# A state-space mixer between two expert layers: x turned in halves over two chunks, routing read ahead of the products, short DVE chains spread, the residual added by POOL

### What does this kernel compute?

```python
def _layernorm(x, axis=-1, eps=1e-05):
    m = jnp.mean(x, axis=axis, keepdims=True)
    v = jnp.var(x, axis=axis, keepdims=True)
    return (x - m) / jnp.sqrt(v + eps)
...
    def _L0_attn_ref(x, W_in, conv_w, conv_b, dt_bias, A_log, D, norm_w, W_out):
...
        zxbcdt = x @ W_in
        z = zxbcdt[..., :D_INNER]
        xBC = zxbcdt[..., D_INNER:D_INNER + CONV_DIM]
        dt = jax.nn.softplus(zxbcdt[..., -NHEADS:] + dt_bias)
        xBC = jax.nn.silu(_causal_depthwise_conv(xBC, conv_w, conv_b))
        xs = xBC[..., :D_INNER].reshape(b, l, NHEADS, HEADDIM)
        Bm = xBC[..., D_INNER:D_INNER + D_STATE]
        Cm = xBC[..., D_INNER + D_STATE:]
        A = -jnp.exp(A_log)
        decay = jnp.exp(dt * A)
...
            h = h * dec_t[:, :, None, None] + (dt_t[:, :, None] * x_t)[..., None] * B_t[:, None, None, :]
            y_t = jnp.einsum('bhpn,bn->bhp', h, C_t)
...
        y = ys.transpose(1, 0, 2, 3) + D[None, None, :, None] * xs
        y = y.reshape(b, l, D_INNER)
        y = _rms(y * jax.nn.silu(z)) * norm_w
        out = y @ W_out
        return _rms(out) + x

    def _L0_ffn_ref(x, router_w, w_gate, w_up, w_down):
...
        logits = xt @ router_w.T
        topk_vals, topk_idx = jax.lax.top_k(logits, TOP_K)
        g = jax.nn.sigmoid(topk_vals)
        g = g / (g.sum(axis=-1, keepdims=True) + 1e-10)
        out = jnp.zeros_like(xt)
        for e in range(E):
            ge = jnp.sum(jnp.where(topk_idx == e, g, jnp.zeros_like(g)), axis=-1)
            h = jax.nn.silu(xt @ w_gate[e]) * (xt @ w_up[e])
            out = out + ge[:, None] * (h @ w_down[e])
        return out.reshape(B, S, D)
    x = L0_attn_x
    x = x + 0.5 * _L0_ffn_ref(_layernorm(x, axis=-1), L0_ffn_router_w, L0_ffn_w_gate, L0_ffn_w_up, L0_ffn_w_down)
    x = x + _L0_attn_ref(_layernorm(x, axis=-1), L0_attn_W_in, L0_attn_conv_w, L0_attn_conv_b, L0_attn_dt_bias, L0_attn_A_log, L0_attn_D, L0_attn_norm_w, L0_attn_W_out)
    x = x + 0.5 * _L0_ffn_ref(_layernorm(x, axis=-1), L0_ffn_router_w, L0_ffn_w_gate, L0_ffn_w_up, L0_ffn_w_down)
    return x
```

### What was edited?

- The eight tiles of x for the sequence after next are turned in two halves, in chunks 4 and 5, and ScalarE and VectorE copy a half at a time; the first convolution group of that sequence moves into chunk 5 and waits for the first half alone.
- ScalarE's order changes: in chunk 5 the SiLU block stands right behind the copy of yT, and in chunk 6 the masks of the chunk after next stand at the end.
- The routing stages are given by two tables, later for the first four sequences. TensorE does turning, logits and counts ahead of the output projection, and VectorE reads logits and counts ahead of the state update.
- VectorE's chains (factors, softplus, choice, rows, table) are divided over neighbouring chunks.
- x + LN(x), until now an activation of ScalarE with the factor rstd + 1, becomes an addition of 512 columns on POOL.
- The rows of the second routed group are scattered in four chunks, four tiles in each, where it was two tiles in each of eight.

```diff
+            def plus(self, pool, b, h):
+                pool.wait_ge(self.s_done, 2 * b + h + 1)
+                at = CT * b + 4 * h
+                nc.gpsimd.tensor_tensor(x_sb[:, at:at + 4, :], x_sb[:, at:at + 4, :], xn_sb[:, at:at + 4, :], ALU.add
+                                        ).then_inc(self.s_plus, 1)
...
-            CONVS = [[(1, 3)], [(1, 4)], [(1, 5)], [(1, 6)], [(1, 7)], [], [(2, 0), (2, 1)], [(2, 2)]]
-            EARLY = (2, 0)
+            CONVS = [[(1, 3)], [(1, 4)], [(1, 5)], [(1, 6)], [(1, 7)], [(2, 0)], [(2, 1)], [(2, 2)]]
+            TURNS = (4, 5)
...
-            STATS, MOMENTS, NORM, TURN, LOGITS, CHOOSE, COUNTS = (6, 7), 9, 10, 11, 13, 14, 15
+            STATS = (6, 7)
+            SLOW = dict(norm=15, turn=16, logits=18, choose=19, counts=21, rows=22, table=24)
+            FAST = dict(norm=11, turn=12, logits=14, choose=15, counts=17, rows=18, table=20)
+            STAGES = [SLOW if q < BATCH // 2 else FAST for q in range(BATCH)]
             LAST_OF = {g.end // CT - 1: g for g in LAYER2}
             GROUP_OF = [g for g in LAYER2 for _ in range(g.tiles // CT)]
             KS = CT // 2
-            SEND = [CT * g.end // CT + COUNTS + 1 for g in LAYER2[0:2]]
+            SEND = [g.end + STAGES[g.end // CT - 1]["table"] for g in LAYER2[0:2]]
+            SENDS = [2, 4]
...
             def sends(t):
                 for g in LAYER2[0:2]:
-                    at = g.first + 2 * (t - SEND[g.index])
+                    n = SENDS[g.index]
+                    at = g.first + n * (t - SEND[g.index])
                     if g.first <= at < g.end:
-                        return range(at, at + 2)
+                        return range(at, min(at + n, g.end))
...
+                        if t // CT + 2 < B and t % CT in (5, 6):
+                            norms.plus(pool, t // CT + 2, t % CT - 5)
...
+                    def turn(b, h):
+                        pe.wait_ge(norms.s_done, 2 * b + h + 1)
+                        if b:
+                            pe.wait_ge(s_ce, 8 * b - 1 + h)
+                        for j in range(4):
+                            last = pe.transpose(b_acc[h][:, j * P:(j + 1) * P], xn_sb[:, CT * b + 4 * h + j, :], ident[:])
+                        last.then_inc(s_tr, 1)
...
-                            pe.wait_ge(s_xl, 2 * b + 2)
+                            pe.wait_ge(s_xl, 2 * b + (1 if g == 0 else 2))
...
-                        if c == 5 and b + 2 < B:
-                            turn(b + 2)
-
-                        convs = [(b + ahead, g) for ahead, g in CONVS[c] if b + ahead < B and (ahead, g) != EARLY]
+                        if b + 2 < B and c in TURNS:
+                            turn(b + 2, TURNS.index(c))
+
+                        convs = [(b + ahead, g) for ahead, g in CONVS[c] if b + ahead < B]
                         if convs:
                             conv(*convs[0], 0, 1)
...
                             conv(seq, g, 2 if n == 0 else 0)
+                        for q in range(ROUTED):
+                            h = since(t, q, "turn")
+                            if h in (0, 1):
+                                g_bank_free(pe)
+                                for n in range(2):
+                                    r.turn(pe, KS * q + 2 * h + n, b_g[:, n * 2 * P:(n + 1) * 2 * P], 4)
+                                g_read[0] = (r.s_xT, KS * q + 2 * h + 2)
+                            if since(t, q, "logits") == 0:
+                                g_bank_free(pe)
+                                for n in range(KS):
+                                    r.logits(pe, KS * q + n, b_g[:, n * 2 * E:(n + 1) * 2 * E], q)
+                                g_read[0] = (r.s_lread, q + 1)
+                            if since(t, q, "counts") == 0 and q in LAST_OF:
+                                g_bank_free(pe)
+                                r.counts(pe, LAST_OF[q], b_g[:, 0:LAST_OF[q].tiles * E], b_g[:, 384:384 + E])
+                                g_read[0] = (r.s_cread, LAST_OF[q].index + 1)
                         if t >= 1:
...
+                    def x_high(b, h):
+                        act.wait_ge(s_tr, 2 * b + h + 1)
+                        if b:
+                            act.wait_ge(s_z, CT * b)
+                            act.wait_ge(s_cv, 8 * b)
+                        nc.scalar.activation(xTb[0][:, 4 + 512 * h:516 + 512 * h], b_acc[h][:], ACT.Copy).then_inc(s_xh, 1)
...
                             front(t + 1)
-                        if t + 2 < TILES:
+                        if t + 2 < TILES and c != 6:
                             mask(t + 2)
-                        if b + 2 < B and c == 5:
-                            x_high(b + 2)
                         if t >= 1:
                             y_copy(t - 1)
+                        if b + 2 < B and c == TURNS[1]:
+                            x_high(b + 2, 1)
+                        if more and c == 5:
+                            silus(b + 1)
                         if more and c < ZSTEPS:
                             z_copy(b + 1, 2 * c)
                         for ahead, g in CONVS[c]:
                             if b + ahead < B:
                                 conv_copy(b + ahead, g)
+                        if b + 2 < B and c == TURNS[0]:
+                            x_high(b + 2, 0)
                         if t >= 1:
                             out_copy(t - 1)
                         if more and c < ZSTEPS:
                             z_copy(b + 1, 2 * c + 1)
...
-                            if since(t, q, NORM) == 0:
+                            h = since(t, q, "norm")
+                            if h in (0, 1):
                                 act.wait_ge(s_fac, q + 3)
-                                for n in range(KS):
-                                    r.normed(act, KS * q + n, CT * q, rstd3[:, 2 * CT:], shift2[:, CT:])
+                                for n in range(2):
+                                    r.normed(act, KS * q + 2 * h + n, CT * q, rstd3[:, 2 * CT:], shift2[:, CT:])
...
-                        if b + 2 < B and c in (6, 7):
-                            norms.plus(act, b + 2, c - 6, rstd_one[:], shift2[:, 0:CT])
-                        if more and c == 5:
-                            silus(b + 1)
+                        if t + 2 < TILES and c == 6:
+                            mask(t + 2)
...
-                            nc.vector.tensor_tensor(xTb[1][:, cols], b_acc[h][:], xTb[0][:, cols].bitcast(fp32),
-                                                    ALU.subtract).then_inc(s_xl, 1)
...
-                        for n in (13, 11, 9, 7, 5, 3):
+                        for n in (13, 11, 9):
+                            ch(nc.vector.scalar_tensor_tensor(out=e3[:], in0=e3[:], scalar=2.0 / n, in1=e1[:], op0=ALU.add, op1=ALU.mult))
+
+                    def dt_last(b):
+
+                        d = dt[b % 2]
+                        for n in (7, 5, 3):
...
-                        rsqrt(ch, rstd3[:, low:high], var3[:, low:high], tn[:, low:high])
-                        if b + 2 < B:
-                            ch(nc.vector.tensor_scalar(rstd_one[:], rstd3[:, CT:2 * CT], 1.0, None, ALU.add))
+                        rsqrt_start(ch, rstd3[:, low:high], var3[:, low:high])
+                        newton(ch, rstd3[:, low:high], var3[:, low:high], tn[:, low:high], 1)
+
+                    def factors_last(b):
+
+                        low, high = spread(b)
+                        newton(ch, rstd3[:, low:high], var3[:, low:high], tn[:, low:high], 2)
                         if b < B:
                             nc.vector.scalar_tensor_tensor(out=shift2[:, 0:high - CT], in0=mv2[:, 0:high - CT, 0], scalar=-1.0,
                                                            in1=rstd3[:, CT:high], op0=ALU.mult, op1=ALU.mult).then_inc(s_fac, 1)
...
                         if t + 1 < TILES:
                             mix(t + 1)
-                        if b + 2 < B and c == 5:
-                            x_low(b + 2)
+                        for q in range(ROUTED):
+                            if since(t, q, "logits") == 0:
+                                r.take(dve, CT * q, CT, GROUP_OF[q].first, b_g[:, 0:CT * E], q)
+                            if since(t, q, "counts") == 0 and q in LAST_OF:
+                                g = LAST_OF[q]
+                                r.bases(dve, rc, g, b_g[:, 0:g.tiles * E], b_g[:, 384:384 + E])
+                        if b + 2 < B and c in TURNS:
+                            x_low(b + 2, TURNS.index(c))
                         after_mid(t)
+                        if c == 2:
+                            factors_last(b)
                         if t + AHEAD < TILES:
...
                         if c == 1:
...
-                        if b >= 1 and c == 2:
+                        if b >= 1 and c == 3:
                             finish_rows(b - 1)
```

(125 more changed lines are left out.)

### What did one profiled run look like?

How to read it: one execution, slowest core, us unless ns; L and a number is a source line. 1 busy time by engine, 2 the same in 40 slices (tenths; PEclk the granted TensorE clock), 3 DMA queues, 4 the chain that set the end, 5 groups by cost and what they waited for, 6 DMA issues and landing times. The chain is left out here.

```text
span 1270.0 us, 23316 instructions
## 1 busy us (share of the span) xinstructions
PE 1062.0 (84%) x6351; PEld 891.6 (70%) x6351; DVE 898.8 (71%) x2699; ACT 772.6 (61%) x1987; POOL 542.5 (43%) x595
## 2 busy tenths in 40 slices
PE   3678989999898999998989879897776999999920
PEld 3567878888776777777767667775555888888810
DVE  7768677778634859776868777576865776888842
ACT  5445755556548877778777747867444665555510
POOL 2625546654042333322323325550560256666665
PEclk9979999999989989898989979998687999999965
DMA  8546454454240000000000000010313334454452
GB/s 273 171 133 206 134 170 151 152 175 111 64 157 15 17 18 18 13 18 14 17 13 18 17 11 30 30 36 1 126 60 134 90 114 136 131 136 131 121 163 75
DMA packets 134330, 114.41 MB, mean 90 GB/s; under 512 B 15424, under 2 KB 118336, under 8 KB 134080
## 3 DMA queue, kind: packets, MB, share of 16 engines
q1 hardware_dynamic: 108864, 64.71, 17.1%
q0 software_dynamic: 16384, 33.59, 8.9%
q10 hardware_dynamic: 8960, 14.63, 3.3%
HBM read 52.90 MB, written 59.97 MB: 89 GB/s over the span
## 5 line engine op out<-in xcount | busy, mean ns | idle before, releaser
L605 POOL DMA_INDIRECT x_dispatched<-xn_sb,row x256 | 251.2, 981 | 238.8 <-DVE row L569 104.4
L380 POOL DMA_INDIRECT f_y_in<-y_dispatched,row x160 | 151.4, 946 | 88.2 <-issue 45.1
L953 POOL TENSOR_TENSOR x_skip<-tok,d_skip 128x256 f32<-128x256 f32 x64 | 40.9, 639 | 316.2 <-DVE y L1385 186.8
L1002 PE MATMUL bank<-xT_high,wc_high 128*128 128x512 f32 x256 | 129.6, 506 | 3.1 <-DVE xT_low L1311 3.1
L380 POOL DMA_INDIRECT y_in<-y_dispatched,row x96 | 96.1, 1001 | 37.8 <-issue 18.3
L1002 PE MATMUL bank<-xT_low,wc_high 128*128 128x512 f32 x256 | 104.2, 407 | 0.0
L1002 PE MATMUL bank<-xT_high,wc_low 128*128 128x512 f32 x256 | 104.2, 407 | 0.0
L770 DVE TENSOR_TENSOR f_hf<-f_sg,banks 128x512 f32<-128x512 f32 x84 | 56.3, 670 | 56.5 <-ACT f_sg L744 48.7
L744 ACT ACTIVATE f_sg<-banks 128x512 f32<-128x512 f32 x84 | 49.2, 585 | 77.1 <-PE banks L716 73.0
L736 PE MATMUL bank<-shared,f_hh 128*128 x326 | 89.1, 349 | 6.7 <-DVE f_yr L793 6.6
L744 ACT ACTIVATE e_sg<-banks 128x512 f32<-128x512 f32 x80 | 46.9, 587 | 77.5 <-PE banks L716 77.4
(11 more groups left out here) (281 smaller groups left out, 3319.8 us busy)
## 6 DMA issues: line engine op xcount, KB each, us to landing
f_xr<-x_dispatched SPq DMA_DIRECT2D x79, 128.0 KB, 2.6
y_dispatched<-f_yr SPq DMA_DIRECT2D x79, 128.0 KB
e_xr<-x_dispatched SPq DMA_DIRECT2D x76, 128.0 KB, 2.2
y_dispatched<-e_yr SPq DMA_DIRECT2D x76, 128.0 KB
w_split<-shared ACTq DMA_DIRECT2D x8, 768.0 KB, 3.6
shared<-w_split SPq DMA_DIRECT2D x8, 768.0 KB, 6.7
x_dispatched<-xn_sb,row POOLq DMA_INDIRECT x256
out_dram<-x_sb SPq DMA_DIRECT2D x8, 512.0 KB, 4.7
```

Of the source, the lines that this page charges most:

```text
L380: nc.gpsimd.indirect_dma_start(out=self.y_in[n % 4][k][:], out_offset=None, in_=self.rows[t], in_offset=bass.IndirectOffsetOnAxis(ap=row[k ...
L605: nc.gpsimd.indirect_dma_start(out=xd_dram[g.x_home], in_=xn_sb[:, t, :], in_offset=None, out_offset=bass.IndirectOffsetOnAxis(ap=row[k][: ...
L953: nc.gpsimd.tensor_tensor(xsd[t % 2][:], tok[t % 2][:, 0:INNER].rearrange("p (h d) -> p h d", d=HD), bc(d_skip[:].unsqueeze(2), [P, HEADS, ...
L1002: last = pe.matmul(acc[:], wc[w][:, tap, k * P:(k + 1) * P], xTb[x][:, at:at + 512], start=(tap == 0 and i == 0), stop=(tap == CONV_K - 1 ...
```

### What were the times without the change?

| what | value |
|---|---|
| median of 3 runs | 1267.65 us (1267.6 to 1268.84) |
| profiled execution | 1271.7 us, span 1270.0 us |
| PE busy | 1062.0 us (84%) |
| DVE busy | 898.8 us (71%) |
| ACT busy | 772.6 us (61%) |
| POOL busy | 542.5 us (43%) |
| mean granted TensorE clock | 0.924 |
| POOL scatter of 128 rows (L605) | 256 times, 981 ns each |

### What was predicted before the run?

TensorE was taken to set the pace in the mixer's eight sequences. Waits 24 us plus clock 9 less a charge of 4 gave 29 us off 1267.65, so 1238 us, between 1214 and 1262.

### Did it help?

Change in run time: +2.9%.

The changed kernel takes 1305.88 us (median of 8 runs, 1302.99 to 1308.86) against 1268.83 us before in the same series: a ratio of 1.0293, 95% interval 1.0277 to 1.031. It is slower by 37 us.

What follows compares the result with a forecast made beforehand.

Steps and rivals of the forecast that it cites:

- the DVE chains are cut in two: VectorE's chains in the mixer: listed among the changes aimed at TensorE's waits, with no size of its own.
- its way to a slower kernel: Mixer: ScalarE's lateness and POOL's eight scatters per late chunk, delaying x_skip, only move waits; near 1275 us, slower 0.09.
- The gain of 24 us for old waits: Mixer, 440 to 880 us: 60% of TensorE's 39.3 us of waits for yT, logits, r_at and r_xT goes, 24 us.
- The charge of 4 us for the SiLU block: ScalarE: next sequence's SiLU block, moved ahead of a convolution copy and out_copy, can delay yT one chunk later; 4 us.
- the rival built on it: ScalarE, behind by the 6.1 us block, makes TensorE wait 3 us in each of six sequences; chance of slower 0.09.
- The clock: Mixer: of 3.6 us lost to lower granted clock after waits, 1.5 comes back in each of six sequences, 9 us.

### Why was the prediction wrong?

- **The main cause.** The forecast was 1238 us, 29 us faster; the kernel became 37 us slower, mainly because half of the softplus chain was moved from the end of chunk 5 to the end of chunk 6. TensorE's program waits for the chain's last result, da, before the first products of the next sequence, and the chain now stands on VectorE behind work that waits for TensorE's last product of chunk 6. The two engines take turns: seven waits of TensorE, 34.2 us, and products at a lower clock behind them. With the chain put back in one piece, the changed kernel takes 1265.5 us instead of 1305.9; that is 40 us for seven operations of about 0.2 us each in each of seven sequences. In the kernel before the cut alone costs 18.6 us; of the difference, 8.7 us is a wait for the logits that the cut shortens there, and the rest was not isolated.
- **The step that failed.** The prediction counted "the DVE chains are cut in two" among the gains and gave the cut no price. It looked at where the old waits were, not at who reads the result of the moved half, and when. The diff had the sign: the masks of chunk 6, which read da, were moved to the end of the chunk.
- **The second cause.** Scattering the second group's rows in the last four chunks, four tiles in each, costs 18 us: put alone into the kernel before, it took the time from 1268.2 to 1286.4 us; undone in the changed kernel, together with an earlier routing of one sequence, it took the time from 1305.9 to 1287.8. The prediction named the scatters only in its way to a slower kernel, and saw there only a late x_skip (a product that POOL makes for y). What it left out is that the last stage starts when POOL's program has ended too: in all eight traces of this case the stage's first product came 9.4 to 11.2 us after the later of POOL's last scatter and TensorE's last projection. In the changed kernel POOL ended 17 us behind TensorE.
- **The gain of 24 us for old waits** (60% of TensorE's waits for yT, the turned y that ScalarE copies, and for three results of the routing: the logits, r_at and r_xT). It was mis-sized, but it exists. With both causes undone the kernel takes 1251.9 us, 16 us less than before, where the whole forecast was 29. With the chain in one piece, these four waits come to 21.9 us over five sequences instead of 33.2, a third less and not 60%. The wait for the logits (11.8 us) goes and that for r_at nearly. The wait for yT, the largest, fell only from 13.0 to 10.7 us and moved: mostly 2.4 us a time in chunk 5 before, it is 3.3 to 3.9 us in chunk 6 of five sequences after. The wait for r_xT grew from 4.2 to 11.2 us, of which one wait alone is 5.6.
- **The charge of 4 us for the SiLU block, and the rival built on it** (ScalarE, late by the block, keeps TensorE waiting for yT in the next chunk). yT was indeed held up by 3.3 us and more in chunk 6, but not because the block stands earlier: with it put back behind the copies the changed kernel took 1310.4 us and yT's waits were 28.8 us instead of 21.1. ScalarE has the same block in front of that copy in either order: 6.1 us, and beside it two table loads of 1.28 us each that the prediction did not count. What the earlier place did hold up is the one long wait for r_xT: 5.6 us, and 0.8 at most with the block put back.
- **The clock.** The forecast gave 9 us back with the waits. The link was right and the direction wrong: over five sequences the granted clock was 0.94 before, 0.92 after, and 0.96 with the chain in one piece, and the same products took 2.0 us more than before with the cut and 5.9 us less without it. In the changed kernel's chunk 6, after an idle stretch of 3.3 us, the product groups of y and of the state took 1.81 and 1.17 us where they took 1.00 and 0.65 a chunk earlier. That is the lower against the upper of the clock's two levels, 1.2 and 2.4 GHz. The upper level returned only after the wait for da had been added to it, some 16 us later; with the chain in one piece the same idle stretch was followed by some 4 us at the lower level.

### What carries over to other kernels?

Before a chain of small operations is spread over more iterations, find the first reader of its result on every engine; if the moved half ends behind work that waits for that reader's own last instruction, the two engines alternate, and the price is the whole way round and not the length of the half. Work that is put off to the end of a stage must be counted against the engine that issues it: it delays what else that engine makes there, and the stage's end.

### What did the runs show of the hardware?

The addition on POOL was not free for VectorE. These are VectorE's and POOL's lines after, in order of time, around the two additions of one sequence:

```profile
651.68 0.41 DVE L1386 TENSOR_TENSOR state_decayed<-state,chunk_decay 128x256 f32<-128x256 f32 x1
657.81 1.29 POOL L210 TENSOR_TENSOR x_sb<-x_sb,xn_sb 128x512 f32<-128x512 f32 x1
657.83 1.57 DVE L1386 TENSOR_TENSOR state_decayed<-state,chunk_decay 128x256 f32<-128x256 f32 x1
667.39 2.16 DVE L1386 TENSOR_TENSOR state_decayed<-state,chunk_decay 128x256 f32<-128x256 f32 x1
667.98 1.28 POOL L210 TENSOR_TENSOR x_sb<-x_sb,xn_sb 128x512 f32<-128x512 f32 x1
```

A VectorE product of two SBUF operands takes 0.41 us alone. Where it started 0.02 us after an addition of 1.29 us it took 1.57 us, and ended 0.30 us behind the addition; the second one took 2.16 us and ended 0.29 us behind the addition, although it had started 0.59 us ahead of it, while POOL was issuing a gather. Over the kernel this group of 56 costs 37.8 us in place of 23.3; the 14.5 us more are all in ten of them, two in each of five sequences, beside ten additions of 12.8 us together. In chunk 6 VectorE waits 1.94 us for TensorE afterwards, so there it cost nothing; in chunk 5 TensorE then waited 0.37 us for y, and what the additions cost in all was not tried. The Trainium skill, "SBUF — State Buffer", says in its section "Who interferes with whom" that a VectorE instruction with two SBUF inputs contends with a GpSimd instruction that reads SBUF, and in "Summary: rules for kernel authors" that the second to issue blocks until the first has finished. The trace agrees for the pair at 657.8 us (1.57 us instead of 0.41). For the pair at 667.4 us it does not: VectorE's product started first and still ended last, and what held it, the gather or the addition, was not isolated.
